# A two-layer graph GRU: layer-1 states turned by VectorE in squares of 32 instead of by TensorE

**Profiler page.** One profiled execution on the slowest core, in us unless ns is written; L12 is line 12 of the kernel. 1 busy time (PEld: TensorE's weight loads), 2 busy tenths in 40 slices (PEclk: granted clock), 3 DMA queues, 4 the chain that ended last, 5 costly groups with the idle time before them and its releaser, 6 DMA issues.

```text
span 937.0 us, 14384 instructions
## 1 busy us (share of the span) xinstructions
PE 910.4 (97%) x5876; PEld 418.2 (45%) x5876; DVE 610.2 (65%) x939; ACT 110.4 (12%) x238; POOL 237.6 (25%) x311
## 2 busy tenths in 40 slices
PE   5899999999999999999999999999999999999996
PEld 1223334344443535454454645546455464653332
DVE  5411414265374848485876958779687897986887
ACT  3220100000101010101001010010100101002553
POOL 1200102032141413141432414324142252441000
PEclk9999999999999999999999999999999999999999
DMA  9999999999999999999999999999999999899992
GB/s 358 420 422 421 421 422 420 421 421 421 420 421 421 407 421 407 422 385 422 378 407 418 370 422 380 409 407 372 422 373 412 409 390 392 333 415 420 402 386 69
DMA packets 53634, 371.62 MB, mean 397 GB/s; under 512 B 5952, under 2 KB 8128, under 8 KB 8896
## 3 DMA queue, kind: packets, MB, share of 16 engines
q1 hardware_dynamic: 53568, 370.70, 97.3%
HBM read 368.58 MB, written 2.10 MB: 396 GB/s over the span
## 4 chain that ended last, share of the span: by engine, by line
PE 89%; DMA 8%; DVE 1%; issue 1%; SPq 0%; ACT 0%; DVEq 0%
PE low L410 35%; PE late L382 25%; PE up L382 20%; DMA ring<-adj_tiles 8%; PE late L433 5%; PE hr_ps L459 1%; PE hr_ps L456 1%; PE iz_ps L456 1%; PE up L456 1%; PE hr_ps L477 1%; PE up L459 0%; SPq L284 0%; SPq L280 0%; DVE sums L710 0%; DVE sums L721 0%
## 5 line engine op out<-in xcount | busy, mean ns | idle before, releaser
L382 PE MATMUL up<-ring,y 128*64 128x512 f32 x728 | 170.1, 603 | 15.5 <-DVE y L738 8.1
L382 PE MATMUL late<-ring,y 128*64 128x512 f32 x728 | 167.9, 596 | 0.8 <-DVE acc L644 0.8
L644 DVE TENSOR_TENSOR acc<-late,acc 128x512 f32<-128x512 f32 x136 | 93.5, 688 | 106.5 <-PE late L382 56.1
L410 PE MATMUL low<-ring,terms 128*64 128x256 f32 x864 | 157.5, 379 | 0.0
L346 POOL TENSOR_TENSOR terms<-y 128x256 f32<-128x256 f32 x108 | 92.5, 857 | 191.1 <-PE low L410 189.9
L655 DVE TENSOR_TENSOR sums<-ring 128x512 f32<-128x512 f32 x108 | 112.9, 1045 | 35.9 <-PE low L410 22.2
L410 PE MATMUL low<-ring,y 128*64 128x256 f32 x864 | 111.6, 379 | 0.0
L410 PE MATMUL low<-sums,y 128*64 128x256 f32 x864 | 111.6, 379 | 0.0
L410 PEld LDWEIGHTS low<-ring,terms 128*64 128x64 f32 x864 | 90.2, 137 | 46.7
L410 PE MATMUL low<-sums,terms 128*64 128x256 f32 x432 | 110.9, 379 | 0.0
L382 PEld LDWEIGHTS up<-ring,y 128*64 128x64 f32 x728 | 49.6, 137 | 109.7 <-issue 90.5
(11 more groups left out here) (107 smaller groups left out, 643.8 us busy)
## 6 DMA issues: line engine op xcount, KB each, us to landing
ring<-adj_tiles SPq DMA_DIRECT2D x302, 1024.0 KB, 11.8
hold<-adj_tiles SPq DMA_DIRECT2D x45, 1024.0 KB, 12.5
hold<-x_feat SPq DMA_DIRECT2D x2, 1024.0 KB, 11.1
out_feat<-hold SPq DMA_DIRECT2D x16, 128.0 KB, 5.1
hs<-x_tok SPq DMA_DIRECT2D x3, 384.0 KB, 14.4
cst<-consts SPq DMA_DIRECT2D x1, 518.0 KB, 7.0
hs<-x_tok SPq DMA_DIRECT2D x1, 512.0 KB, 11.9
hs<-x_tok SPq DMA_DIRECT2D x1, 256.0 KB, 6.0
```

The source lines that it names most:

```text
L382: last = pe.matmul(acc[half, :], st[:, c, cols], tile[:, c, :], start=first and c < 2, stop=True, skip_group_check=True)
L410: return pe.matmul(low[bank][half, part], st, moving, start=first, stop=True, skip_group_check=True)
L644: dve.tensor_tensor(acc2[:, row, :], late[g % 2][:, :], acc2[:, row, :], ALU.add).then_inc(late_added, 1)
```

**Timings so far.**

- median of 3 runs: 939.23 us
- the profiled execution's own time: 939.09 us
- its span in the trace: 937.0 us
- TensorE (PE) busy: 910.4 us, 97%
- VectorE (DVE) busy: 610.2 us, 65%
- GpSimd (POOL) busy: 237.6 us, 25%
- ScalarE (ACT) busy: 110.4 us, 12%
- HBM read and written over the span: 396 GB/s
- granted TensorE clock, mean: 0.999 of full speed
- chain that ended last: PE / DMA / DVE: 89% / 8% / 1%

**Computes.**

```python
def _ggc(x, adj, W, wih, whh, bih, bhh):      # D = 64, N = 8192 nodes
    m = adj @ (x @ W)
    gi = m @ wih.T + bih
    gh = x @ whh.T + bhh
    i_r, i_z, i_n = jnp.split(gi, 3, axis=-1)
    h_r, h_z, h_n = jnp.split(gh, 3, axis=-1)
    r = jax.nn.sigmoid(i_r + h_r)
    z = jax.nn.sigmoid(i_z + h_z)
    n = jnp.tanh(i_n + r * h_n)
    return (1.0 - z) * n + z * x
h = jnp.maximum(_layernorm(x, axis=-1), 0.0)
h1 = jax.nn.relu(_ggc(h, adj, W1, wih1, whh1, bih1, bhh1))
return x + jax.nn.relu(_ggc(h1, adj, W2, wih2, whh2, bih2, bhh2))
```

**Change tried.** The state's ReLU moves from GpSimd (`keep_state`) to ScalarE and writes `hs` alone. VectorE then reads `hs` and writes `y` with eight transposes in squares of 32, each over 32 partitions and four chunks. A chunk of 64 partitions by 64 columns of `hs` becomes a chunk of `y`, so the order of tokens within a block changes, and with it the layout of the inputs and the transposes of the layer's input on TensorE (four of 64 columns, all written to the lower partitions, and two copies by ScalarE). The turn moves to place 4, the due tiles to place 7, and `cut` puts up to eight single tiles (before, six) ahead of the doubles from step 4 on. The fore tiles stand at other places, and GpSimd's `column_sum` runs later in its step.

```diff
-    GATES_AT, TURN_AT, DUE_AT = 2, 5, 6
+    GATES_AT, TURN_AT, DUE_AT = 2, 4, 7
-    FORE_AT[1] = [(6, (15, 0)), (7, (14, 0)), (10, (13, 0)), (11, (12, 0)), (14, (11, 0))]
-    FORE_AT[2] = [(6, (15, 1)), (7, (14, 1)), (10, (13, 1)), (11, (12, 1))]
-    FORE_AT[3] = [(6, (15, 2)), (7, (14, 2)), (10, (13, 2))]
+    FORE_AT[1] = [(8, (15, 0)), (9, (14, 0)), (11, (13, 0)), (12, (12, 0)), (14, (11, 0))]
+    FORE_AT[2] = [(8, (15, 1)), (9, (14, 1)), (11, (13, 1)), (12, (12, 1))]
+    FORE_AT[3] = [(8, (15, 2)), (9, (14, 2)), (11, (13, 2))]
-        cut = len(single) if t < 4 else min(DUE_AT, len(single))
+        cut = len(single) if t < 4 else min(8, len(single))
-        t_ps = hr[0][:, S_PART]
+        t_ps = hr[0].rearrange("p (c n) -> p c n", n=P)
...
# GpSimd
-            def keep_state(t):
-                pool.wait_ge(mix_ready, t + 1)
-                pool.tensor_scalar(hs[:, t, :], mix[0], 0.0, None, ALU.max).then_inc(hs_kept, 1)
             for t in range(NB):
-                if t >= 1:
-                    keep_state(t - 1)
-                    column_sum(t - 1)
                 for kind, i, j in TURN[t]:
                     if kind == "both":
+                        if j == max(t - 2, 0):
+                            column_sum(t - 1)
                         column_terms(i, j)
                 cat_state(t, t)
-            keep_state(NB - 1)
...
# TensorE
-                for k in range(2):
-                    last = pe.transpose(t_ps[:, k * P:(k + 1) * P], hs[:, b, k * P:(k + 1) * P], cst[:, IDENT])
+                for c in range(C):
+                    last = pe.transpose(t_ps[LO, c], hs[:, b, c * D:(c + 1) * D], cst[:, IDENT])
                 last.then_inc(h0_turned, 1)
-            def turn_h1(t):
-                pe.wait_ge(mix_ready, t + 1)
-                for k in range(2):
-                    last = pe.transpose(t_ps[:, k * P:(k + 1) * P], mix[0][:, k * P:(k + 1) * P], cst[:, IDENT])
-                last.then_inc(h1_turned, 1)
...
# ScalarE
-                act.activation(hs[:, ORDER[i], :], t_ps, ACT.Copy).then_inc(h0_kept, 1)
+                dst = hs[:, ORDER[i], :].rearrange("p (c n) -> p c n", n=D)
+                act.activation(dst[LO], t_ps[LO, :, 0:D], ACT.Copy)
+                act.activation(dst[HI], t_ps[LO, :, D:P], ACT.Copy).then_inc(h0_kept, 1)
-                act.wait_ge(h1_turned, t + 1)
-                act.activation(y[:, t, :, Y2], t_ps.rearrange("p (c d) -> p c d", d=D), ACT.Relu)\
-                    .then_inc(h1_kept, 1)
+                act.wait_ge(mix_ready, t + 1)
+                act.activation(hs[:, t, :], mix[0], ACT.Relu).then_inc(hs_kept, 1)
...
# VectorE
+            def turn_h1(t):
+                dve.wait_ge(hs_kept, t + 1)
+                for h, f, g in product(range(2), repeat=3):
+                    src = hs[64 * h + 32 * f:64 * h + 32 * f + 32, t, :].rearrange("p (c g n) -> p c g n", g=2, n=32)
+                    dst = y[64 * h + 32 * g:64 * h + 32 * g + 32, t, :, 32 * f:32 * f + 32]
+                    ins = dve.transpose(dst, src[:, :, g, :])
+                ins.then_inc(h1_kept, 1)
+
             def first_layer(n, t):
...
+                if t >= 1 and n == TURN_AT:
+                    turn_h1(t - 1)
```

More of the change, by code:

```diff
@@ L3 @@
 from contextlib import ExitStack
+from itertools import product
 def adjacency_gru_two_layers(nc: bass.Bass, adj: bass.AP, x: bass.AP, x_feat: bass.AP, consts: bass.AP, out: bass.AP):
@@ L263, in adjacency_gru_two_layers @@
         mix_ready = sem("mix_ready")
-        h1_turned = sem("h1_turned")
         h1_kept = sem("h1_kept")
@@ L407, in both_product, with part_product @@
                 b11, t2, b21, b22 = y[:, j, 0:2, Y2], y[:, j, 0:2, Y1], y[:, j, 2:4, Y2], y[:, j, 2:4, Y1]
-                def product(bank, half, part, st, moving, first=False):
+                def part_product(bank, half, part, st, moving, first=False):
                     return pe.matmul(low[bank][half, part], st, moving, start=first, stop=True, skip_group_check=True)
                 for u in range(2):
-                    product(0, LO, N_PART, b11[:, u], a11[:, u], opens and u == 0)
-                    product(0, HI, N_PART, b21[:, u], a12[:, u], opens and u == 0)
+                    part_product(0, LO, N_PART, b11[:, u], a11[:, u], opens and u == 0)
+                    part_product(0, HI, N_PART, b21[:, u], a12[:, u], opens and u == 0)
                 pe.wait_ge(terms_ready, m + 1)
-                product(1, LO, S_PART, t4[:, 0], a22[:, 0], opens)
-                product(1, HI, S_PART, t4[:, 1], a22[:, 1], opens)
+                part_product(1, LO, S_PART, t4[:, 0], a22[:, 0], opens)
+                part_product(1, HI, S_PART, t4[:, 1], a22[:, 1], opens)
                 pe.wait_ge(s1_ready, m + 1)
                 for u in range(2):
-                    product(1, LO, N_PART, t1[:, u], s1[:, u])
-                    product(0, HI, S_PART, t3[:, u], s3[:, u])
+                    part_product(1, LO, N_PART, t1[:, u], s1[:, u])
+                    part_product(0, HI, S_PART, t3[:, u], s3[:, u])
                 pe.wait_ge(s4_ready, m + 1)
                 for u in range(2):
-                    product(0, LO, S_PART, t2[:, u], s2[:, u])
-                    last = product(1, HI, N_PART, b22[:, u], s4[:, u])
+                    part_product(0, LO, S_PART, t2[:, u], s2[:, u])
+                    last = part_product(1, HI, N_PART, b22[:, u], s4[:, u])
                 last.then_inc(tile_done, 1)
@@ L497, in step_of_chain @@
                     gate_products(0, t - 1)
-                if t >= 1 and n == TURN_AT:
-                    turn_h1(t - 1)
             for t in range(NB):
@@ L750, in first_layer @@
                     if t >= 2:
-                        dve.wait_ge(h1_turned, t - 1)
                         dve.wait_ge(hs_kept, t - 1)
@@ L785, in _ @@
             dve.wait_ge(hs_kept, NB)
-            dve.wait_ge(h1_turned, NB)
             for k, (row, before) in enumerate(LAST):
@@ L814 @@
     a = {k: np.asarray(v) for k, v in inputs.items()}
-    adj = a["adj"].reshape(NB, BLK, NB, 2, 2, P)
+    adj = a["adj"].reshape(NB, BLK, NB, 2, C, D)
     adj_tiles = np.empty((NB, NB, P, C, BLK), adj.dtype)
     for i in range(NB):
-        adj_tiles[i] = adj[i].transpose(1, 4, 3, 2, 0).reshape(NB, P, C, BLK)
-    x_tok = np.ascontiguousarray(a["x"].reshape(NB, 2, 2, P, D).transpose(3, 0, 2, 1, 4)).reshape(P, NB * C, D)
+        adj_tiles[i] = adj[i].transpose(1, 2, 4, 3, 0).reshape(NB, P, C, BLK)
+    x_tok = np.ascontiguousarray(a["x"].reshape(NB, 2, C, D, D).transpose(1, 3, 0, 2, 4)).reshape(P, NB * C, D)
     x_feat = np.ascontiguousarray(a["x"].reshape(NB, 2, BLK // 2, D).transpose(1, 3, 0, 2)).reshape(P, NB, BLK // 2)
```

**Outcome.** Slower: a run takes 0.85% more time than it did.

The changed kernel takes 947.06 us (946.90 to 947.85) against 939.30 us for the kernel before on the same chip: slower by 7.8 us, a ratio of 1.0085 (95% interval 1.0073 to 1.0098). The forecast was 934.5 us, with a range up to 939.0.

The account below looks back on a forecast made before the run. The prediction took TensorE to bound the kernel from about 119 us on, with transfers close behind. Its terms summed as 939.2 - 6.8 + 1.0 + 1.5 = 934.9 us; likeliest 934.5 us, range 930.5 to 939.0.

Parts of the forecast that it names:

- The saving: TensorE, all steps but the first: fifteen pairs of 128x128 transposes of some 0.45 us taken off, giving 6.8 us.
- The transposes: VectorE, eight a step, some 2 us, expected hidden; TensorE may wait some 0.2 us from step twelve on: 1 us.
- The doubles without singles between them: Steps fourteen and fifteen: doubles run with no single between, about 1 to 2 us each, charged 1.5 us in all.
- The transfers: Loads after about 119 us: close behind TensorE, but not the limit there.
- The way named as the strongest against the forecast: VectorE falls behind from step ten, 1.5 us in each of six; runs of doubles cost 4 us: 945 us; slower 0.09.
- The sum of 934.9 us: Whole kernel: 939.2 - 6.8 + 1.0 + 1.5 = 934.9 us, with 934.5 us given as likeliest.

**Why the prediction was wrong.**

(A step finishes one row of tiles. A double is a tile that serves both layers in that step and needs four sums from VectorE; a single serves one layer. Due tiles are the layer-2 tiles that need the newly turned state. A late addition is VectorE's addition of a layer-2 product out of one of the two banks that TensorE fills in turn. Place n is the n-th tile of a step, counted from 0.)

The main cause of the outcome: VectorE's eight transposes take 2.51 us a step and stand in its queue ahead of late additions that TensorE waits for. In steps 9 to 16 TensorE loses 0.5 to 1.2 us a step by it, 6.8 us in all by the starts in the traces, which is as much as the change saves on TensorE. With one unturned copy of 0.28 us in place of the transposes the kernel took 940.67 us, 6.4 us less than the changed kernel's 947.06. That the kernel became slower, and not only no faster, comes from what was moved together with the turn: the doubles wait for their sums (5.6 us), and due tiles wait behind a sum whose tile has not landed (2.3 us).

The account of the difference between the two profiled spans, 9.0 us before rounding, by TensorE's starts:

| what | us |
|---|---|
| transposes off TensorE, 0.52 us in each of steps 4 to 16 | -6.8 |
| late additions behind VectorE's transposes, steps 9 to 16 | +6.8 |
| doubles that wait for their sums, steps 10 to 15 | +5.6 |
| due tiles behind a sum whose tile has not landed, steps 5 to 7 | +2.3 |
| steps 1 to 3 | +0.5 |
| behind step 16 | +0.6 |

Point by point:

- **The saving, said to be 6.8 us from fifteen pairs of transposes of 0.45 us.** The size came out, but by other factors, so in part by luck: thirteen pairs of 0.52 us in steps 4 to 16. Steps 1 to 3 show no saving; they are 0.5 us longer together. Where nothing waits the saving is seen in full (17.06 us from the gates to the first double in steps 4 and 8, against 17.58 us in the kernel before with only the new order of tiles).
- **The transposes, said to be some 2 us a step and hidden except for 0.2 us in late steps, 1.0 us in all.** The step that failed. The mechanism, an addition that comes later, was named, but its term was 6.8 us. The forecast took the slack of the due tiles (three tiles, 5 us) for the slack of the turn. The nearer deadline is the addition right behind it: TensorE alternates between two banks, so the addition of place 4 has to be done when place 5 ends. In step 13 that was 2.44 us after the transposes began, and 2.51 us of transposes and the addition's own 0.69 us don't fit. The price starts at step 9, not 12, because place 4 is a layer-2 tile from there on.
- **The doubles without singles between them, charged 1.5 us.** They cost 5.6 us. About 1.7 us is what the forecast meant: with GpSimd's column sum put back at the start of the step the doubles are still 0.85 us late in each of steps 14 and 15. That 1.5 us came so near is partly luck, as it was reckoned for 14 and 15 doubles, and these steps have 11 and 12 (33.22 and 36.24 us without waits, 3.02 us each). The other 3.9 us come from the column sum, which the change moved in among the last doubles, where it and the terms behind it slow VectorE's sums; with it back at the start of the step, steps 10 to 13 had no such wait. The prediction did not look at this move. In these steps it costs only together with the new order: with VectorE's turn in the old order the column sum was as late, and the doubles of steps 10 to 13 took 35.37 us, as before the change. Moving it back alone took the kernel only to 945.97 us, because the early place costs some 2.5 of the 3.9 us in steps 3 and 14.
- **The transfers "close behind, but not the limit" after 119 us.** Missed for steps 5 to 7. TensorE reaches the due tiles of step 5 at 261.83 us, VectorE waits 4.55 us for the tile of the first double, and the addition that the due tiles need stands behind it; 2.3 us go back in the three steps. In the kernel before with only the new order the tile came no earlier, but TensorE reached the due tiles at 264.06 us, 2.2 us later (its step 3 is longer, and TensorE turns the states itself, 0.52 us a step), and had no such wait.
- **The way named as the strongest against the forecast, 945 us: VectorE behind by 1.5 us in each of six steps, and 4 us for runs of doubles.** The total is close to the 947.06 us measured, and its first half is the mechanism that the runs showed; a slower kernel was given a chance of 0.09. Its parts fit less well: eight steps and 6.8 us, not 9, and 5.6 us in the doubles, of which 3.9 had a cause that it did not name.
- **The sum of 934.9 us** (the forecast given was 934.5) thus missed by some 5.8 us on the transposes, 4.1 on the doubles and 2.3 on the transfers.
- **The order as a whole.** Alone, with TensorE's turn, it took 942.47 us, 3.2 us more than before. With VectorE's turn the old order is worse: 950.45 us, as two sums then stand with the transposes ahead of the addition. So the new order serves the turn, but has its own price.

What stays open: steps 1 to 3 (0.5 us) were not taken apart by a run. The 0.6 us behind step 16 go with the granted clock of that execution: the stretch took 75.0 us at a mean of 0.94 of full speed, and 74.4 us at 0.98 both before the change and with one copy in place of the transposes. This is part of why the profiled spans differ by 9.0 us and the medians by 7.8.

**What to carry to other kernels.**

Work moved from the limiting engine to one with free time (VectorE 65% busy here) has to fit the shortest wait that stands behind it in that engine's queue, not the deadline of its own result: 2.51 us of transposes and an addition of 0.69 us had 2.44 us until TensorE wanted the bank. Before moving it, list what the engine does next in program order, and when the other engine takes that; with two banks the addition of a tile has the time of one tile, 1.72 us here. And a helper moved to a place with more time (the column sum) can slow its neighbour there: 0.94 us for a sum, not 0.68.

**What the runs showed of the hardware that was not expected.**

VectorE's square transposes cost far more than their elements say. The groups of the kernel after, and of the kernel with one copy (instruction, count, busy us, mean ns):

```profile
L739 DVE STREAM_TRANSPOSE y<-hs 32x128 f32<-32x128 f32 x128 | 38.7, 302 | 5.9 <-ACT hs L594 4.3
```

```profile
L736 DVE COPY y<-hs 128x256 f32<-128x256 f32 x16 | 4.6, 289 | 4.3 <-ACT hs L594 4.3
```

One transpose of 32 partitions and 128 columns takes 302 ns, more than a copy of the whole state of 128 partitions and 256 columns (289 ns). Eight of them take 2.51 us, for what held TensorE 0.52 us by its starts and ScalarE, which copied the result out, 0.38 us.

The Trainium skill, "VectorE: DVE Perf Modes", section "The three transpose paths", gives 311 ns for a 128x128 transpose in bf16 by VectorE, in blocks of 32x32 only, and 390 ns by TensorE. The trace's 302 ns for one instruction, in float32, is near the first figure, although each moves 32 partitions only; by the number of instructions that the turn needs, TensorE's path was the cheaper one here.

VectorE's sums take 0.67 to 0.69 us where GpSimd is idle and up to 1.25 us beside its operations, and each of the two operations of GpSimd's column sum 0.45 us alone against up to 1.0 us beside a sum. The late additions, which read one input from a bank of TensorE's results, take 0.67 to 0.69 us with or without GpSimd beside them.

The Trainium skill, "SBUF — State Buffer", section "SBUF: two separate sides", says that a GpSimd operation that reads SBUF and a VectorE operation with two SBUF inputs lock each other out of a shared pair of ports. The trace agrees that both get longer where they overlap: the third sum of a double takes 0.94 us with the column sum beside it and 0.68 us without, and the column sum's first operation 0.90 and 0.45 us.
